# Position rows behind the second score slot, and a first attention that begins with batch 0 alone

### Which function is being tuned?

```python
x = x + attn0(layernorm(x))            # 16 heads of 16, ALiBi bias, causal
x = x + moe0(layernorm(x))             # 16 experts, top 2, and a shared expert
x = x + attn1(layernorm(x))            # 16 query heads, 4 key heads, rotary
x = x + moe1(layernorm(x))

def attn0(x):                          # x: (2, 1024, 256)
    q, k, v = heads(x @ wq + bq), heads(x @ wk + bk), heads(x @ wv + bv)
    scores = einsum('bhqd,bhkd->bhqk', q, k) / sqrt(16)
    scores = scores + slopes[:, None, None] * (k_pos - q_pos) + causal
    out = einsum('bhqk,bhkd->bhqd', softmax(scores), v)
    return merge(out) @ wo + bo
```

### What was edited?

The position rows of a later round, on GpSimd, were issued as soon as the values products of a round were done, behind eight copies into `VS`; now they wait for the second score slot of the following round, and come behind the first of the eight copies. `P1` goes from slot 1 to slot 0. The front does the norm, the turns and the values of batch 0 only (the values between the maxima of round 0); the norm of batch 1, its turns (slots 2 to 5), its values (slots 8 to 11) and the projection of round 1 (slots 6 and 7) go inside round 0, whose 36 maxima for round 1 lie in slots 12 to 23. The loads of x, weights and constants are put in another order, the second half of `QS` and `KS` is cleared later, and the bias `bob` is added to x after the first values are staged.

```diff
-        X_AT = {-1: "P0", 1: "P1", 3: "S1", 5: "B1", 7: "W1a", 9: "W1b", 13: "S0", 15: "B0", 17: "W0a", 19: "W0b"}
-        MAX_AT = [[] for _ in range(24)]
+        X_AT = {-1: "P0", 0: "P1", 3: "S1", 5: "B1", 7: "W1a", 9: "W1b", 13: "S0", 15: "B0", 17: "W0a", 19: "W0b"}
+        X_FIRST = {6: "P0", 7: "P1"} | {s: use for s, use in X_AT.items() if use in OWN}
+        MAX_AT, MAX_FIRST = [[] for _ in range(24)], [[] for _ in range(24)]
         for i in range(MAXES):
             MAX_AT[7 + i * 16 // MAXES].append(i)
+            MAX_FIRST[12 + i * 12 // MAXES].append(i)
...
+            rows_of_x(0)
+            rows_of_x(1)
+            sp.dma_start(wqk[:], A["wqk"][0]).then_inc(a0["w_in"], 16)
...
+            rows_of_x(2)
+            rows_of_x(3)
...
-            sp.wait_ge(cleared, 4)
+            sp.wait_ge(cleared, 2)
             stack(0, 0, "front", 0)
             neg_rows(0, 0)
+            sp.wait_ge(cleared, 4)
             stack(1, 1, 0, 0)
...
+            def stage(n, g, b, par=None):
                 for kt in range(TB):
+                    if kt == 1 and par is not None:
+                        positions(g, par)
                     src = ...
                     last = nc.gpsimd.tensor_copy(VS[:, b, kt, :, 0:16], ...)
...
             with pool.Fori(0, 3) as k:
                 g = pool.snap(k + 1)
-                pool.wait_ge(a0["pv"], 24 * (2 * k + 1))
+                pool.wait_ge(a0["scores"], 24 * (2 * k + 1) + 2)
                 pool.wait_ge(pool_ready, 2)
-                stage(2 * k + 2, g, 0)
-                positions(g, 0)
-                pool.wait_ge(a0["pv"], 24 * (2 * k + 2))
+                stage(2 * k + 2, g, 0, 0)
+                pool.wait_ge(a0["scores"], 24 * (2 * k + 2) + 2)
                 pool.wait_ge(pool_ready, 2)
-                stage(2 * k + 3, g, 1)
-                positions(g, 1)
+                stage(2 * k + 3, g, 1, 1)
...
# ScalarE, in step()
+                    if kind == 0 and s in (2, 3, 4, 5):
+                        take_rows(LN[0], s + 2, PS[:, 4 + s % 2, :])
...
# VectorE
-            for g in range(4):
+            for g in range(2):
                 dve.wait_ge(x_in[g], 16)
                 layer_norm(LN[0], g, 4)
...
+            def norm_behind(s):
+                if s in (-1, 1):
+                    g = (s + 5) // 2
+                    dve.wait_ge(x_in[g], 16)
+                    norm_stats(range(4 * g, 4 * g + 4))
+                elif s in (0, 2):
+                    g = s // 2 + 2
+                    norm_scale(range(4 * g, 4 * g + 4))
+                    norm_rows(LN[0], range(4 * g, 4 * g + 4))
+                elif s in (8, 9, 10, 11):
+                    take_v(s - 4, PS[:, 4 + s % 2, :])
+                elif s == 16:
+                    dve.wait_ge(pool_ready, 3)
...
             for i in range(MAXES):
                 row_max(0, 0, i)
+                if i % 9 == 4:
+                    take_v(i // 9, PS[:, i // 9 % 2, :])
...
# TensorE
-            layer_norm(LN[0])
+            for i in range(4):
+                turn_rows(LN[0], i, PS[:, i, :])
...
+                    if kind == 0 and s in (2, 3, 4, 5):
+                        if s >= 4:
+                            pe.wait_ge(LN[0]["xt"], s + 1)
+                        turn_rows(LN[0], s + 2, PS[:, 4 + s % 2, :])
...
+                        if kind == 0 and s in (8, 9, 10, 11):
+                            pe.wait_ge(v_taken, max(4, s - 5))
+                            project_v(s - 4, PS[:, 4 + s % 2, :])
...
-            for i in range(NT // 2):
-                pe.wait_ge(LN[0]["xt"], i + 1)
-                ...
             for i in range(MAXES):
                 max_scores(0, 0, i, 128)
+                if i % 9 == 4:
+                    ...
+                    project_v(i // 9, PS[:, i // 9 % 2, :])
             turn(0, 0, 0, "front")
```

More of the change, by code:

```diff
@@ L322, in build @@
         const_in = sem("const_in"); x_in = [sem(f"x_in{i}") for i in range(4)]; ident_in = sem("ident_in"); w_in = sem("w_in")
-        consts_made = sem("consts_made")
+        consts_made = sem("consts_made"); late_in = sem("late_in")
         dve_done = sem("dve_done")
@@ L328, in build @@
         LN = [{k: sem(f"ln{n}_{k}") for k in ("xn", "t", "xt")} for n in range(4)]
-        v_ready = sem("v_ready"); v_taken = sem("v_taken"); bo_added = sem("bo_added")
+        v_ready = sem("v_ready"); v_taken = sem("v_taken")
         cleared = sem("cleared")
@@ L384, in chunk_index, with x_uses, max_uses @@
             return CHUNKS_FRONT + CHUNKS_STEP * n + (4 * p + CHUNKS[p].index(use))
-        X_AT = {-1: "P0", 1: "P1", 3: "S1", 5: "B1", 7: "W1a", 9: "W1b", 13: "S0", 15: "B0", 17: "W0a", 19: "W0b"}
-        MAX_AT = [[] for _ in range(24)]
+        X_AT = {-1: "P0", 0: "P1", 3: "S1", 5: "B1", 7: "W1a", 9: "W1b", 13: "S0", 15: "B0", 17: "W0a", 19: "W0b"}
+        X_FIRST = {6: "P0", 7: "P1"} | {s: use for s, use in X_AT.items() if use in OWN}
+        MAX_AT, MAX_FIRST = [[] for _ in range(24)], [[] for _ in range(24)]
         for i in range(MAXES):
             MAX_AT[7 + i * 16 // MAXES].append(i)
+            MAX_FIRST[12 + i * 12 // MAXES].append(i)
+        def x_uses(kind):
+            return X_FIRST if kind == 0 else X_AT
+        def max_uses(kind):
+            return MAX_FIRST if kind == 0 else MAX_AT
         SLOTS = [(qc, kt, pair) for qc, kt in UNITS for pair in range(2)]
@@ L395, in _, with rows_of_x @@
             sp.dma_start(ident[:], A["c_ident"]).then_inc(ident_in, 16)
-            for i in range(4):
+            def rows_of_x(i):
                 sp.dma_start(X[:, 4 * i:4 * i + 4, :], A["x"].rearrange("(t p) d -> p t d", p=P)[:, 4 * i:4 * i + 4, :]).then_inc(x_in[i], 16)
+            rows_of_x(0)
+            rows_of_x(1)
+            sp.dma_start(wqk[:], A["wqk"][0]).then_inc(a0["w_in"], 16)
             sp.dma_start(masksf[:], A["c_masks"]).then_inc(const_in, 16)
             sp.dma_start(bqk[:], A["bqk"]).then_inc(const_in, 16)
-            sp.dma_start(before[:], A["c_before"]).then_inc(const_in, 16)
-            sp.dma_start(small[:], A["c_small"].to_broadcast([P, SMALL])).then_inc(const_in, 16)
-            sp.dma_start(numbers[:], A["c_numbers"]).then_inc(const_in, 16)
             sp.dma_start(bvb[:], A["bv"].to_broadcast([P, D])).then_inc(w_in, 16)
+            sp.dma_start(wv[:], A["wv"].rearrange("(c p) n -> p c n", p=P)).then_inc(w_in, 16)
+            rows_of_x(2)
+            rows_of_x(3)
             sp.dma_start(bob[:], A["bo"].to_broadcast([P, D])).then_inc(w_in, 16)
-            sp.dma_start(wv[:], A["wv"].rearrange("(c p) n -> p c n", p=P)).then_inc(w_in, 16)
             sp.dma_start(wo0[:], A["wo0"].rearrange("g p n -> p g n")).then_inc(w_in, 16)
-            sp.dma_start(wqk[:], A["wqk"][0]).then_inc(a0["w_in"], 16)
+            sp.dma_start(before[:], A["c_before"]).then_inc(late_in, 16)
+            sp.dma_start(small[:], A["c_small"].to_broadcast([P, SMALL])).then_inc(late_in, 16)
+            sp.dma_start(numbers[:], A["c_numbers"]).then_inc(late_in, 16)
             def stack(n, par, kind, at):
@@ L564, in stage @@
                 last.then_inc(a0["staged"], 1)
+            pool.wait_ge(v_taken, NT // 4)
+            pool.wait_ge(pool_ready, 2)
             stage(0, 0, 0)
+            pool.wait_ge(w_in, 64)
+            pool.wait_ge(LN[0]["xn"], NT)
+            nc.gpsimd.tensor_tensor(X[:], X[:], bob[:, None, :].to_broadcast([P, NT, D]), ALU.add).then_inc(pool_ready, 1)
+            pool.wait_ge(v_taken, NT // 2)
             stage(1, 0, 1)
@@ L683, in layer_norm, with take_rows, clear @@
                         behind(g)
-            act.wait_ge(ident_in, 16)
-            for par in range(2):
+            def take_rows(ln, i, bank):
+                act.wait_ge(ln["t"], i + 1)
+                nc.scalar.activation(XT[:, :, 2 * i * P:(2 * i + 2) * P], bank.rearrange("p (c t) -> p c t", c=KC), ACT.Copy).then_inc(ln["xt"], 1)
+            def clear(par):
                 for stacked in (QS, KS):
                     nc.scalar.activation(stacked[:, par].rearrange("p h t -> p (h t)"), ident[:, 0:1].to_broadcast([P, 4 * SEQ]), ACT.Copy, scale=0.0).then_inc(cleared, 1)
-            layer_norm(LN[0], 4)
+            act.wait_ge(ident_in, 16)
+            clear(0)
+            for i in range(4):
+                take_rows(LN[0], i, PS[:, i, :])
             def probs(n, s, wait_free):
@@ L719, in step @@
                         probs(n, s, not (isinstance(n, int) and n == 0 and s < 4))
-                    if kind != 7 and X_AT.get(s, "")[:1] == "P":
-                        high_part(n + 1, int(X_AT[s][1]), 1 - b, kind, n)
+                    use = x_uses(kind).get(s, "")
+                    if kind != 7 and use[:1] == "P":
+                        high_part(n + 1, int(use[1]), 1 - b, kind, n)
+                    if kind == 0 and s in (2, 3, 4, 5):
+                        take_rows(LN[0], s + 2, PS[:, 4 + s % 2, :])
                     if s == 9:
```

(59 more changed lines are left out.)

### Where does the old version spend its time?

One profiled execution on the slowest core, in us unless ns is written; L12 is line 12 of the kernel. 1 busy time (PEld: TensorE's weight loads), 2 busy tenths in 40 slices (PEclk: granted clock), 3 DMA queues, 4 the chain that ended last, 5 costly groups with the idle time before them and its releaser, 6 DMA issues.

```text
span 1852.2 us, 29762 instructions
## 1 busy us (share of the span) xinstructions
PE 1642.5 (89%) x9136; PEld 1099.2 (59%) x9137; DVE 1007.7 (54%) x2099; ACT 748.5 (40%) x1616; POOL 605.3 (33%) x632
## 2 busy tenths in 40 slices
PE   4888779778888999956999998999899999799996
PEld 3444445444546766733676766666576677577664
DVE  5654355446555633375666665666466666455334
ACT  4033224333342233314655564556455556222331
POOL 4001110111000167407544454445345451003772
PEclk9699899899988999977999999999899999889998
DMA  5123212312306123430221011111110111251335
GB/s 134 31 49 61 47 30 48 63 31 38 55 25 215 36 92 99 117 117 1 37 16 18 13 38 12 17 15 35 13 19 13 37 15 13 73 169 42 98 97 174
DMA packets 94295, 104.24 MB, mean 56 GB/s; under 512 B 53086, under 2 KB 80352, under 8 KB 92864
## 3 DMA queue, kind: packets, MB, share of 16 engines
q1 hardware_dynamic: 82912, 72.31, 18.2%
q0 software_dynamic: 11264, 30.43, 6.2%
HBM read 66.64 MB, written 19.01 MB: 46 GB/s over the span
## 4 chain that ended last, share of the span: by engine, by line
PE 58%; DMA 16%; DVE 12%; issue 6%; SPq 4%; POOL 3%; ACT 1%; DVEq 0%; POOLq 0%; ACTq 0%
PE PS L1616 10%; DMA rows<-rc 10%; PE PS L1652 7%; PE PS L1823 5%; PE PS L1572 4%; PE PS L1412 4%; PE PS L1559 4%; PE PS L1786 3%; DVE MXP L972 3%; PE PS L1432 3%; PE PS L1448 3%; DMA NB<-rows 3%; PE PS L1549 2%; DMA QS<-mh 2%; PE PS L1639 2%
## 5 line engine op out<-in xcount | busy, mean ns | idle before, releaser
L1270 DVE TENSOR_REDUCE mneg<-PS 128x1 f32<-128x128 f32 (+7 forms) x256 | 193.1, 755 | 229.6 <-PE PS L1826 227.0
L697 ACT ACTIVATE PT<-PS 128x1024 f32<-128x1024 f32 (+1 forms) x192 | 153.2, 811 | 268.9 <-PE PS L1436 169.5
L845 ACT ACTIVATE P<-PS,mneg 128x128 f32<-128x128 f32 (+7 forms) x256 | 189.9, 742 | 143.9 <-DVE mneg L1270 141.6
L1823 PE MATMUL PS<-KK,QH 128*128 128x512 f32 (+3 forms) x768 | 223.8, 400 | 20.4 <-issue 12.9
L972 DVE TENSOR_REDUCE MXP<-PS 128x4 f32<-128x512 f32 x288 | 189.4, 687 | 54.2 <-PE PS L1414 52.2
L1412 PE MATMUL PS<-KS,QS 128*128 128x512 f32 (+3 forms) x384 | 158.9, 470 | 38.2 <-DVE MXP L972 17.9
L583 POOL DMA_INDIRECT xs<-xrows,src_row x96 | 93.1, 970 | 293.7 <-DVE wS L1213 261.9
L1559 PE MATMUL PS<-ident,P 128*128 128x128 f32 x1152 | 179.1, 280 | 10.4 <-ACT P L845 7.2
L1823 PEld LDWEIGHTS PS<-KK,QH 128*128 128x128 f32 x768 | 128.2, 191 | 74.6 <-issue 56.5
L754 ACT ACTIVATE sg<-PS 128x176 f32<-128x176 f32 x160 | 50.8, 318 | 297.9 <-PE PS L1616 297.9
L1432 PE MATMUL PS<-QS,KS 128*128 128x512 f32 (+2 forms) x384 | 122.9, 410 | 41.6 <-DMA QS<-mh 41.6
(11 more groups left out here) (176 smaller groups left out, 2971.5 us busy)
## 6 DMA issues: line engine op xcount, KB each, us to landing
W<-in_w_dram SPq DMA_DIRECT2D x6, 2816.0 KB
QS<-QK SPq DMA_DIRECT2D x128, 64.0 KB, 2.4
KS<-QK SPq DMA_DIRECT2D x128, 64.0 KB, 2.3
yg<-yrows SPq DMA_DIRECT2D x32, 256.0 KB, 4.3
NB<-rows SPq DMA_DIRECT2D x128, 64.0 KB, 3.6
xrows<-XN SPq DMA_DIRECT2D x2, 2048.0 KB, 34.7
QS<-in_c_rows_dram POOLq DMA_DIRECT2D x32, 80.0 KB, 2.5
KS<-in_c_rows_dram POOLq DMA_DIRECT2D x32, 80.0 KB, 7.0
```

What stands on the lines that cost most here:

```text
L697: nc.scalar.activation(PT[:, s % 4, :, lo:QC], PS[:, 2 * (s % 2):2 * (s % 2) + 2, lo:QC], ACT.Exp, scale=0.25).then_inc(a0["probs"], 1)
L845: nc.scalar.activation(P1[:, s % 4, 0:unit_width(s)], scored, ACT.Exp, bias=mneg1[:, s % 4:s % 4 + 1], accum_out=sum1[:, j % 2, 2 * h + i: ...
L1270: nc.vector.reduce_max(mneg1[:, s % 4:s % 4 + 1], scored, AXX, negate=True).then_inc(a1["maxed"], 1)
L1823: nc.tensor.matmul(PS[:, bank, at:at + width], q[:, p, h, queries], k[:, b, k0:k0 + width], start=start, stop=(q is QL and bank != parts[- ...
```

### How fast was the old version?

| | before |
|---|---|
| median of 3 runs | 1857.24 us (1855.85 to 1857.38) |
| the profiled execution | 1853.89 us, span 1852.2 us |
| busy: PE / DVE / ACT / POOL | 1642.5 / 1007.7 / 748.5 / 605.3 us |
| scores L1432: busy, idle before them | 122.9 us, 41.6 us <- DMA QS<-mh 41.6 |
| maximum products L1412: busy, idle before them | 158.9 us, 38.2 us |
| DMA QS<-mh in the chain that ended last | 2% of the span |

### What was predicted before the run?

TensorE was taken to pace a round of the first attention, except at two waits for transfers. Terms in us: -25 (maxima rows) + 9 (moved rows) - 7 (P1) + 1 (front) = -22, so about 1835, between 1821 and 1850.

### What happened to the run time?

Change in run time: +2.3%.

The changed kernel takes 1897.09 us (median of 4 runs, 1892.46 to 1907.5) against 1856.55 us before: a ratio of 1.023, 95% interval 1.0183 to 1.0277. It is 40 us slower where 22 us faster were forecast. The profiled executions differ by 46 us (spans 1898.4 and 1852.2 us).

A forecast was written before the change was run, and what follows sets the result against it.

The forecast's parts named there:

- the two small rows of maxima: Head of a round: first scores wait for these rows; landing in 2.33 us, seven waits fall from 41.6 to 16.3 us.
- a new wait of 3.8 at the head of round 0: Front: round 0 now waits bare for its maxima rows; counted within the front's 1 us loss.
- the moved rows: First maximum product waits for position issues and the first head's stacked copies: 1 to 2 us in six rounds, 9 in all.
- The strongest way to the other side: Position rows delay stacked copies 4.6 us in six rounds, and round 0 grows 12 us: 1865 us; chance of slower 0.07.
- P1 (the projection of the next round) one slot earlier: Six rounds: stacked copies start about one score slot (1.2 us) sooner, giving 7 us back.
- the front would lose 1 us: Opening and round 0: stacked copies start some 11 us earlier, work moves inside round 0, TensorE's idle time moves; 1 us lost.
- its other side: The slower case: round 0 with 36 maxima in 12 slots grows by 12 us, part of 1865 us; slower 0.07.

### Why was the prediction wrong?

The main cause, outright: the position rows of a round (bias rows that GpSimd loads, 640 KB) take some 15 us from their first issue to their last landing even when little runs beside them, and the change put them where only some 7 us are left before their first user, the first maximum product, at the same moment as the 512 KB of stacked copies that this user needs as well. Together both take longer, 20 us each, and the first maximum product of a round comes 24.8 us after the first scores instead of 15.7 (third round; 23.9 to 25.3 instead of 13.4 to 15.7 in the five rounds from there on). Undoing this one move, with all else as changed, brought the kernel from a ratio of 1.023 to 1.0046; the move made alone in the kernel before gave 1.0162; without any position rows in the rounds the ratio was 0.9777.

The 7 us are worked out: without position rows the first maximum product came 11 us after the first scores, and the rows' first issue lies 3.9 us behind these (230.44 against 226.55 us).

Point by point:

- That the two small rows of maxima would land in about 2.3 us and 25 us of waits would go was right: 2.19 us each, and the wait of the scores for them fell from 41.6 to 14.6 us, by 27.0 (some 30 in the six rounds, less a new wait of 3.8 at the head of round 0, which the prediction foresaw).
- That the moved rows would delay the first maximum product by 1 to 2 us a round, 9 us in all, is the step that failed. The six waits before it grew from 11.6 to 79.7 us together, by 68 us, or 11.3 a round. The only figure that the prediction gave for it is the time in which GpSimd issues the eight transfers (2.05 + 2.04 us), not the time in which they move. That was in the trace of before: the last transfer of a load lands 11.7 us after its issue, 15.2 us after the first. It did less harm there, since the load began at the end of a round, 23 us ahead of its first user (200.38 against 223.64 us); the small maxima rows met it, and lost 4.6 us.
- The strongest way to the other side named the right mechanism, the position rows delaying the stacked copies, and 1865 us. It gave the copies the delay of the maxima rows, 4.6 us a round. But the copies of one head are eight transfers, and they were complete only when the position rows were: at 251.3 and 250.7 us. With half of the rows' bytes a round took 57.9 us, with all of them 68.5, with none 54.0.
- That P1 (the projection of the next round) one slot earlier would give 7 us holds only with the position rows at their old place: a round then took 61.9 us against 62.8 before, 5 us in six rounds (P1 alone was not run). In the changed kernel it gave nothing: with the rows moved a round took 68.3 us with P1 where it was and 68.5 with P1 earlier.
- That the front would lose 1 us was wrong as well: round 0's last maximum product came 13.5 us later than before. Round 0 itself, from its first scores to that product, grew from 48.8 to 63.0 us, about the 12 us that the prediction set down for its other side. The front was to give this back, and did not: the first scores of round 0 came at 87.6 us against 88.3. Its maxima did begin 15.7 us earlier, but the second load of position rows had moved into the stacked copies of round 0, because its half of the operands is cleared later. With that load held back the front's maxima ended 14 us earlier in the trace, the first scores came at 79.5 us and round 0 ended 9 us earlier, although the load now met the maxima rows of round 0, for which TensorE waited 10.0 us instead of 3.8. Without these 6.2 us the first scores would come at 73.3, 15 us earlier than before, and the front and round 0 together would lose nothing; that is an estimate. In the whole kernel's time this run, at a ratio of 1.019 with an interval from 1.0126 to 1.0254, did not stand out from the changed kernel, so the 9 us are shown in that stage only.

Sum of what was measured: in the six rounds +68 us of waits before the first maximum products and -30 before the first scores, which is 38, where the rounds grew by 34 (what makes the 4 between is open); ahead of them 14 for the front and round 0; 48 to 49 together. The first scores of round 7 come 49.7 us later in the trace (569.3 against 519.6), of which 46 are left at the end of the profiled execution and 40 in the medians. Where the last few microseconds come back behind the first attention is open.

The prediction counted waits alone, and a wait cost more than itself. In the third round TensorE stood still for 13.5 us up to 251.4 us; its granted clock fell to 0.50 (the lower level, 1.2 GHz) at 242.8 us, within that wait, and came back to 1.00 at 256.5. So the first maximum product, of 128x512, took 0.79 us, where one at the full clock takes 0.50. Over the six rounds the granted clock was 0.90 in the changed kernel and 0.99 without position rows, and the same 1752 matmuls took TensorE 295.9 us against 285.4.

Why only some four packets at once: the Trainium skill, page "DMA: Bandwidth & Descriptors", section "Why a DMA increments its semaphore by 16 and not by 1", says that a transfer goes to k DMA engines, where k is the largest number up to 16 that divides the slowest dimension of both its sides; for rows on five partitions that makes five. The trace agrees in the loads with packets of 8 and 16 KB, of which never more than five were under way at once. Why eight such transfers, issued 0.5 us apart, together stay at five is open, and with packets of 4 KB up to 21 were under way, so there their number is not that of the engines. The same section of the Trainium skill says that the count of a semaphore shared by transfers in flight can be filled by the early completions of a later one. The trace agrees: of the eight transfers that the kernel before issues from 200.4 to 203.9 us, half read as landed within 2.5 us of their issue, so by 206.4 us, when 13 of the 40 packets had ended and four whole transfers would be 20; the last transfer lands 11.7 us after its issue.

Whether the rows, at the new place and without the copies beside them, would still be late was not run by itself. By the 15.2 us of before, and their first issue 3.9 us behind the first scores, they would land 19 us behind those scores, 8 us after the point at which a round without rows has its first maximum product. That is an estimate.

### What carries over to other kernels?

Before a transfer is moved off a collision, measure it from its first issue to its last landing, and see whether that fits between its new place and its first user; here 15 us went into a gap of 7. Where several transfers share a semaphore, read the largest landing time and not the median. And ask what the transfer meets at its new place: a small transfer that loses 4.6 us to it says little of what a large one will lose. Last, a wait is not all that it costs: look at TensorE's granted clock behind it.

### What did the hardware show that was not expected?

- A load of 640 KB in rows of five partitions keeps only about four packets of 16 KB under way (60.9 to 65.0 us of packets in 16 us), and never more than five. It lasted 15.2 us when it met only the maxima rows, 20.3 when it met the stacked copies.
- Packets of 4 KB for the same bytes ran 8.7 at a time, but took 0.69 us each, 112.9 us in sum against 60.9 for those of 16 KB; the load was hardly shorter (12.9 us against 16.4 from first to last packet), and a round gained 2.9 us.
- The position rows cost 7.9 us a round even at their old place (61.9 us with, 54.0 without). Of these, 5.4 are the longer wait for the maxima rows at the head of a round (40.4 us in six rounds against 7.8), and 2.1 are TensorE itself, which takes 298.1 us instead of 285.4 for the same 1752 matmuls in the six rounds, at a granted clock of 0.94 instead of 0.99.
